# Mixture-of-experts tiles: the expert weights fetched anew for every tile into fixed places, without the copy on ACT

## What was changed

Every tile now fetches its own expert's 384 KB, whether or not the tile before used the same expert, into the place of its number in the turn (8 fixed places, in the same memory as the ring before). PE reads these places itself and waits for the load's semaphore. The copy on ACT, its 4 places and its semaphore go; a place is loaded again once the down matmul of the tile 8 earlier is done (`ty_ok`), where before it was once ACT had copied that tile's weights. ACT no longer reads registers in each turn, SP reads two of them for each tile instead of four, and two rows of the tile table (first tile of its expert, place in the ring) are not computed. Tiles beyond those in use fetch the last expert's weights.

```diff
@@ -44,7 +44,6 @@
 ROW = 274
 SLOTCOL, WCOL, DESTCOL = 256, 262, 268
 PICK = 4
-NSTAGE = 4
 CAP = P + T
 TILES = E + (T * TOPK - E) // P + 1
 RING = 8
@@ -217,27 +216,22 @@
         start_e = sb("start_e", [P, E])
         ended = sb("ended", [P, 2, E])
         own = sb("own", [P, 2, E])
-        used_t = sb("used_t", [P, 2, E])
-        used_e = sb("used_e", [P, E])
         tinfo = sb("tinfo", [P, 6 + NROWS, 2])
         wqk_flat = wqk_sb[:, :, :].rearrange("p c f -> p (c f)")
         diag = [wqk_flat[:, 0:NROWS * P].rearrange("p (k t) -> p k t", k=NROWS),
                 wqk_flat[:, NROWS * P:NROWS * TILES].rearrange("p (k t) -> p k t", k=NROWS)]
         treg = tsb[0:1, :, :].bitcast(I32)
-        tturn = sb("tturn", [P, 2])
         tslot = sb("tslot", [P, 2 * P])
         tfirst = sb("tfirst", [P, 2 * P])
         sgu_sb = sb("sgu_sb", [P, KC, 2 * ISH])
         sdown_sb = sb("sdown_sb", [P, ISH // P, D])
 
-        w_ring = flat[:, at:at + RING * WROW]
+        w_t = [flat[:, at + i * WROW:at + (i + 1) * WROW] for i in range(RING)]
         assert RING * WROW <= 2 * H * S
         moe_at = taken[0]
         x_all = carve(RING * ROW).rearrange("p (j r) -> p j r", j=RING)
         x_t = [x_all[:, j, :] for j in range(RING)]
         y_t = [carve(D) for _ in range(RING)]
-        stage = [flat[:, i * WROW:(i + 1) * WROW] for i in range(NSTAGE)]
-        assert NSTAGE * WROW <= at
         xT_t = [carve(KC * P) for _ in range(2)]
         PT += [flat[:, moe_at + i * QT * S:moe_at + (i + 1) * QT * S].rearrange("p (k q) -> p k q", k=QT)
                for i in range(NPT - 2)]
@@ -428,10 +421,10 @@
             with eng.Fori(1, TILES // RING) as g:
                 turn(g, True)
 
-        TOPS = (E * CAP - P, 1, (RING - 1) * WROW, (E - 1) * P)
+        TOPS = (E * CAP - P, (E - 1) * P)
 
         def tile_row(k):
-            return (pS[0], pT[0], pS[0], pT[0], pF[0])[k - START][:, 0 if k < FRESH or k == EROW else 2 * P:]
+            return (pS[0], pT[0], pS[0])[k - START][:, 2 * P if k == EROW else 0:]
 
         def tile_values(engine, k, first, n):
             return nc.values_load_multi_w_load_instructions(
@@ -542,36 +535,35 @@
             def load_rows(first, j):
                 sp.dma_start(x_t[j], xs[bass.ds(first, P), :]).then_inc(x_in[j // PICK], 16)
 
-            def load_weights(row, fresh, slot, j):
-
-                sp.dma_start(w_ring[:, bass.ds(slot, WROW)], experts[bass.ds(row, P), :],
-                             cond=fresh, bounds_check="skip_entire_dma").then_inc(w_in[j], 16)
+            def load_weights(row, j):
+
+                sp.dma_start(w_t[j], experts[bass.ds(row, P), :]).then_inc(w_in[j], 16)
 
             def load_turn(g):
 
-                first, fresh, slot, row = (tile_values(mybir.EngineType.SP, k, g * RING, RING) for k in range(4))
+                first, row = (tile_values(mybir.EngineType.SP, k, g * RING, RING) for k in range(2))
                 for j in range(RING):
                     t = g * RING + j
                     sp.wait_ge(tT_ok, t - RING + 1)
                     apart(sp)
                     sp.wait_ge(tw_ok, (g - 1) * RING + (j // PICK + 1) * PICK)
                     load_rows(first[j], j)
-                    sp.wait_ge(staged_ok, t - RING + 1)
+                    sp.wait_ge(ty_ok, t - RING + 1)
                     apart(sp)
-                    load_weights(row[j], fresh[j], slot[j], j)
+                    load_weights(row[j], j)
 
             sp.wait_ge(treg_ok, 1)
             sp.wait_ge(sT_ok, B * H)
-            first, fresh, slot, row = (tile_values(mybir.EngineType.SP, k, 0, RING) for k in range(4))
+            first, row = (tile_values(mybir.EngineType.SP, k, 0, RING) for k in range(2))
             for j in range(AHEAD):
-                load_weights(row[j], fresh[j], slot[j], j)
+                load_weights(row[j], j)
             sp.wait_ge(pad_out, NPAD * 16)
             for i in range(2):
                 sp.wait_ge(scat_ok[i], B // 2 * QT * TOPK * 16)
             for j in range(RING):
                 load_rows(first[j], j)
                 if j >= AHEAD:
-                    load_weights(row[j], fresh[j], slot[j], j)
+                    load_weights(row[j], j)
             with sp.Fori(1, TILES // RING) as g:
                 load_turn(g)
 
@@ -828,20 +820,11 @@
             for n in range(SHN):
                 shared_silu(n, n % 2)
 
-            def stage_weights(t, j, g, rep, slot):
-                act.wait_ge(w_in[j], (g + 1) * 16)
-                if rep >= NSTAGE:
-                    act.wait_ge(ty_ok, t - NSTAGE + 1)
-                act.activation(stage[j % NSTAGE], w_ring[:, bass.ds(slot, WROW)], ACT.Copy).then_inc(staged_ok, 1)
-
             def turn(g, steady):
-                slots = tile_values(mybir.EngineType.Activation, 2, g * RING, RING)
                 for j in range(RING):
-                    stage_weights(g * RING + j, j, g, RING if steady else j, slots[j])
                     if steady or j >= 1:
                         silu(g * RING + j - 1, (j - 1) % 2, RING if steady else j - 1)
 
-            act.wait_ge(treg_ok, 1)
             turns(act, turn)
             silu(TILES - 1, (TILES - 1) % 2, RING)
             for n in range(SHN, NT):
@@ -1172,25 +1155,16 @@
             dve.tensor_tensor(own[:, :, :], by_tile(start_e[:, :]), of_tile, ALU.is_le)
             tab.link(dve.tensor_tensor(ended[:, :, :], by_tile(end_e[:, :]), of_tile, ALU.is_le))
             dve.tensor_reduce(tinfo[:, 0, :], ended[:, :, :], AX_X, ALU.add)
-            dve.tensor_scalar(used_e[:, :], nt_e[:, :], 0.0, None, ALU.is_gt)
             tab.link(dve.tensor_tensor(own[:, :, :], own[:, :, :], ended[:, :, :], ALU.subtract))
-            tab.link(dve.tensor_tensor(used_t[:, :, :], ended[:, :, :], by_tile(used_e[:, :]), ALU.mult))
             dve.tensor_tensor(ended[:, :, :], ended[:, :, :], by_tile(nt_e[:, :]), ALU.mult)
             tab.link(dve.tensor_tensor(own[:, :, :], own[:, :, :], by_tile(run[:, :]), ALU.mult))
             dve.tensor_reduce(tinfo[:, 1, :], ended[:, :, :], AX_X, ALU.add)
-            dve.tensor_reduce(tinfo[:, WSLOT, :], used_t[:, :, :], AX_X, ALU.add)
             tab.link(dve.tensor_reduce(tinfo[:, 2, :], own[:, :, :], AX_X, ALU.add))
 
             dve.tensor_scalar(tinfo[:, 3, :], tinfo[:, 0, :], float(E - 1), float(CAP), ALU.min, ALU.mult)
             tab.link(dve.tensor_tensor(tinfo[:, 4, :], tile_no, tinfo[:, 1, :], ALU.subtract))
             dve.tensor_scalar(tinfo[:, 5, :], tinfo[:, 2, :], float(-P), None, ALU.add)
             dve.tensor_scalar(tinfo[:, EROW, :], tinfo[:, 0, :], float(E - 1), float(P), ALU.min, ALU.mult)
-            dve.tensor_scalar(tturn[:, :], tinfo[:, WSLOT, :], 0.5 - RING / 2, 1.0 / RING, ALU.add, ALU.mult)
-            tab.link(dve.tensor_scalar(tinfo[:, FRESH, :], tinfo[:, 4, :], 0.0, None, ALU.is_equal))
-            tab.link(dve.tensor_scalar(tturn[:, :], tturn[:, :], ROUND, -ROUND, ALU.add, ALU.add))
-            tab.link(dve.scalar_tensor_tensor(tinfo[:, WSLOT, :], tturn[:, :], float(-RING), tinfo[:, WSLOT, :],
-                                              ALU.mult, ALU.add))
-            dve.tensor_scalar(tinfo[:, WSLOT, :], tinfo[:, WSLOT, :], float(WROW), None, ALU.mult)
             tab.link(dve.tensor_scalar(tinfo[:, 4, :], tinfo[:, 4, :], float(P), None, ALU.mult))
             tab.link(dve.tensor_tensor(tinfo[:, START, :], tinfo[:, 4, :], tinfo[:, 5, :], ALU.min))
             for k, of in ((START, START), (START + 1, 4)):
@@ -1203,7 +1177,7 @@
             ins.then_inc(diag_ok, 1)
             shared_gated(1, 1)
             dve.wait_ge(rows_of_tiles_ok, 1)
-            for k, row in enumerate((START, FRESH, WSLOT, EROW)):
+            for k, row in enumerate((START, EROW)):
                 ins = dve.tensor_copy(treg[:, k, 0:TILES], tile_row(row)[0:1, 0:TILES])
             ins.then_inc(treg_ok, 1)
             tab.link(dve.tensor_scalar(tslot[:, 0:TILES], tile_row(START)[:, 0:TILES], part_f[:, 2:3], None, ALU.add))
@@ -1492,13 +1466,13 @@
                 ins.then_inc(tT_ok, 1)
 
             def gate_up(t, j, g, rep):
-                pe.wait_ge(staged_ok, t + 1)
+                pe.wait_ge(w_in[j], (g + 1) * 16)
                 pe.wait_ge(tx_ok, t + 1)
                 if rep >= 2:
                     pe.wait_ge(th_ok, t - 1)
                 for w in range(2):
                     for c in range(KC):
-                        ins = pe.matmul(pT[j % 2][:, w * P:(w + 1) * P], stage[j % NSTAGE][:, c * 2 * P + w * P:c * 2 * P + (w + 1) * P],
+                        ins = pe.matmul(pT[j % 2][:, w * P:(w + 1) * P], w_t[j][:, c * 2 * P + w * P:c * 2 * P + (w + 1) * P],
                                         xT_t[j % 2][:, c * P:(c + 1) * P], start=(c == 0), stop=(c == KC - 1))
                 ins.then_inc(tg_ok, 1)
 
@@ -1506,7 +1480,7 @@
                 pe.wait_ge(th_ok, t + 1)
                 if rep >= 2:
                     pe.wait_ge(te_ok, t - 1)
```

(7 more changed lines are left out.)

## What the kernel has to compute

```python
def _moe_forward(hidden_states, gate_w, gate_bias, eg_w, eu_w, ed_w, sg_w, su_w, sd_w):
    ...
    scores = jax.nn.sigmoid(logits) + gate_bias
    ...
    topk_w, topk_i = lax.top_k(masked_scores, K)
    ...
    h = jax.nn.silu(jnp.einsum('th,eih->eti', x, eg_w)) * jnp.einsum('th,eih->eti', x, eu_w)
    routed = jnp.einsum('eti,ehi,te->th', h, ed_w, comb)
    return (shared + routed).reshape(B, S, H)
```

## Where the time went without the edit

| | |
|---|---|
| time, median of 3 runs (range) | 907.31 us (900.58 to 909.28) |
| profiled execution: time, span | 906.26 us, 904.4 us |
| PE / DVE / ACT / POOL busy over the span | 64% / 67% / 46% / 39% |
| DMA queue q1 (SP), packets' share of 16 engines | 45.7%, 116.31 MB |
| DMA queue q0 (POOL's scatters) | 12.2%, 38.65 MB |
| loads of rows, loads of weights issued in the tile loop | 160, 160 (most of the latter skipped by their condition) |

### Profiler output for the unedited kernel

How to read it: one execution, slowest core, us unless ns; L and a number is a source line. 1 busy time by engine, 2 the same in 40 slices (tenths; PEclk the granted TensorE clock), 3 DMA queues, 4 the chain that set the end, 5 groups by cost and what they waited for, 6 DMA issues and landing times.

```text
span 904.4 us, 16337 instructions
## 1 busy us (share of the span) xinstructions
PE 581.8 (64%) x3876; PEld 448.4 (50%) x3876; DVE 609.7 (67%) x1665; ACT 417.5 (46%) x705; POOL 354.4 (39%) x378
## 2 busy tenths in 40 slices
PE   0000000046687878877877745999999999999983
PEld 0000000033354544545444335888888888888882
DVE  8169999805537677686866557466766666667578
ACT  0247677123455463545553420455555655555410
POOL 6792000011120363443633527255555555555500
PEclk9999999986798797969797655999999999999997
DMA  9999999064753644716264102556576565555396
GB/s 335 271 345 402 410 428 380 10 94 102 144 71 105 78 103 70 108 51 95 88 96 137 63 35 109 156 169 183 168 220 199 157 204 162 150 166 152 101 392 258
DMA packets 73435, 157.50 MB, mean 174 GB/s; under 512 B 11512, under 2 KB 55338, under 8 KB 69146
## 3 DMA queue, kind: packets, MB, share of 16 engines
q1 hardware_dynamic: 57396, 116.31, 45.7%
q0 software_dynamic: 13824, 38.65, 12.2%
q10 hardware_dynamic: 2176, 2.10, 0.7%
HBM read 156.22 MB, written 45.56 MB: 223 GB/s over the span
## 4 chain that ended last, share of the span: by engine, by line
PE 45%; DVE 27%; issue 10%; ACT 6%; DMA 4%; SPq 4%; POOL 3%; ACTq 1%; DVEq 0%; POOLq 0%
PE pT L1501 17%; DVE ring L899 10%; PE pF L1509 6%; PE pS L1491 3%; DMA ring<-in_table 3%; PE pF L1422 3%; PE pC L1385 2%; ACT ring L835 2%; PE pF L1448 2%; SPq L470 2%; DVE nmax L999 2%; PE pF L1306 2%; DVE ring L1292 2%; DMA ring<-parts 1%; POOL xs L660 1%
## 5 line engine op out<-in xcount | busy, mean ns | idle before, releaser
L702 POOL DMA_INDIRECT ys<-ring x160 | 153.4, 959 | 136.6 <-DVE ring L1249 70.6
L1501 PE MATMUL pT<-ring 128*128 128x128 f32 x1280 | 173.9, 279 | 16.8 <-ACT ring L835 11.8
L1501 PEld LDWEIGHTS pT<-ring 128*128 128x128 f32 x1280 | 155.3, 191 | 28.9 <-ACT ring L835 19.7
L999 DVE TENSOR_REDUCE nmax<-pS 128x2 f32<-128x512 f32 x128 | 86.8, 689 | 97.4 <-PE pS L1325 91.8
L835 ACT ACTIVATE ring<-ring 128x768 f32 x160 | 134.0, 838 | 19.2 <-PE pF L1509 16.3
L899 DVE TENSOR_TENSOR ring<-ring 128x3072 f32<-128x3072 f32 x29 | 107.2, 3698 | 30.4 <-ACT ring L718 27.9
L660 POOL DMA_INDIRECT xs<-x,slot_u x96 | 94.0, 980 | 66.7 <-DVE slot_u L1138 40.2
L718 ACT ACTIVATE ring<-ring 128x3072 f32<-128x3072 f32 x30 | 82.9, 2763 | 74.9 <-DMA ring<-in_table 74.9
L1256 DVE TENSOR_TENSOR ring<-ring,pT 128x128 f32<-128x128 f32 x160 | 45.7, 285 | 78.2 <-ACT ring L820 78.2
L1509 PE MATMUL pF<-ring 128*128 128x256 f32 x320 | 95.7, 381 | 0.3 <-DVE ring L1256 0.3
L1306 PE MATMUL pF<-ident,ring 128*128 128x128 f32 x64 | 13.0, 337 | 126.0 <-ACT ring L752 122.7
(11 more groups left out here) (237 smaller groups left out, 997.2 us busy)
## 6 DMA issues: line engine op xcount, KB each, us to landing
ring<-in_experts SPq DMA_DIRECT2D x160, 384.0 KB
ring<-in_table SPq DMA_DIRECT2D x30, 1536.0 KB, 12.1
ring<-xs SPq DMA_DIRECT2D x160, 137.0 KB
ring<-parts SPq DMA_DIRECT2D x96, 128.0 KB, 5.4
ring<-ys SPq DMA_DIRECT2D x8, 1536.0 KB, 19.4
xs<-padrow SPq DMA_DIRECT2D x4, 2192.0 KB, 10.0
ring<-in_table SPq DMA_DIRECT2D x2, 1280.0 KB, 7.7
ys<-ring POOLq DMA_INDIRECT x160
```

The source lines that it names most:

```text
L702: pool.indirect_dma_start(ys, bass.IndirectOffsetOnAxis(row_u[:, j:j + 1], 0), y_t[j], None)\
L999: dve.tensor_reduce(nmax[:, i, :], pS[i % 2][:, :].rearrange("p (t k) -> p t k", t=QT), AX_X, ALU.max, negate=True).then_inc(max_ok, 1)
L1501: ins = pe.matmul(pT[j % 2][:, w * P:(w + 1) * P], stage[j % NSTAGE][:, c * 2 * P + w * P:c * 2 * P + (w + 1) * P], xT_t[j % 2][:, c * P:( ...
```

## Measured

The edit cost 4.0% of the run time.

The changed kernel takes 943.94 us (median of 4 runs, 936.88 to 947.75) against 908.29 us before (4 runs, 900.58 to 910.0): a ratio of 1.040, 95% interval 1.032 to 1.048. It is slower, by about 36 us. The profiled execution took 936.88 us with a span of 935.0 us, 30.6 us longer than the span of before.

A forecast was written before the change was run, and what follows sets the result against it. The prediction took DMA to bound the tile loop at 1.98 us a tile against PE's 1.73; 0.25 us more for each of 160 tiles gave 40 us, less some for better packing: 940 us, range 912 to 962.

The forecast's parts named there:

- step on ACT's copy: Tile loop: PE's 10.7 us of recorded waits for ACT's copy made removal worth some 14 us over 160 tiles, if nothing else changed.
- PE set the pace before: Tile loop of the kernel before, 600 to 840 us: PE busy for 225.34 of 240 us, 1.73 us a tile.
- The price of a tile: Tile loop, DMA engines: 1.03 us for 384 KB of weights plus 0.95 us for rows and results, 1.98 us a tile.
- The idea that full engines pack better: Tile loop, other side: at 400 GB/s and more DMA needs 1.65 us a tile, PE stays bound, about 897 us.
- The discount: Whole kernel: some of the 40 us loss taken off, as saturated engines may pack better than the shares add up.
- the shorter table work: Tile table: the shorter work on it saves a microsecond or two.
- The lead: Weight places in the tile loop: freed only after the down matmul, they still leave about six tiles of lead.

## Looking back

### Why the prediction was right, and where a term of it was not

The prediction said 940 us, slower, because fetching 384 KB for every tile takes the tile loop from PE's pace to that of the DMA engines. That came true: 943.94 us against 908.29, a ratio of 1.040. Its step on ACT's copy did not hold.

**The main cause is the DMA engines' time.** From 600 to 840 us their share rose from 0.59 to 0.98, with 341 GB/s in place of 174, and a tile went from 1.73 to 1.94 us. When each load of weights was cut to 16 of 128 partitions (48 KB), with every wait and the whole order left alone, the kernel took 898.24 us, and PE was busy again for 229.22 of 240 us (206.62 with full loads). And with full loads for every tile, but ACT's copy and the early release of the places as in the kernel before, it took 932.42 us, 27 us more than the 905.56 us of the kernel before, timed beside it.

**PE set the pace before: right.** PE was busy for 225.34 of 240 us there, at a DMA share of 0.59. With the 48 KB loads the loop goes back to 1.69 us a tile.

**The price of a tile, forecast at 1.98 us of the engines' time: right, a little high.** The forecast read it from the shares of a loop that didn't fill the engines: 1.03 us for 384 KB of weights, 0.95 us for rows and results. Measured, the sum is 1.91 us, from the two queues' shares of 0.810 and 0.170, and a tile took 1.94 us. SP's queue took 0.387 x 240 us for 139 loads of rows and about 11 of weights before, and 0.810 x 240 us for 123 and 122 after; the two together give 0.59 us for rows and 0.99 us for weights, with 0.33 us for the results beside them. So the shares added up within 4% in this kernel. The idea that full engines pack better, up to the 427 GB/s of the scan, did not come true: they moved 341 GB/s. The scan's loads are 1536 KB each; here packets of rows, weights and results are mixed, and which of these differences matters was not tried.

The Trainium skill, page "DMA: Bandwidth & Descriptors", section "Where 436 GB/s comes from", says that about 358 GB/s of a core's share of HBM binds a transfer between HBM and SBUF. The 341 GB/s of the loop would fit that, but this kernel's scan, which reads HBM into SBUF, moved 431 GB/s at a share of 1.01, and when each load of weights brought only 96 of 128 partitions the engines were full at 293 GB/s; so the figure is not the bound here.

**That the number came so close is in part luck.** The sum gave 40 us, and something was taken off for a better packing that did not come. The discount stood in for a price that was a little high, 1.98 us against the 1.94 us that a tile took, and for a loop that started 3.3 us earlier (at 572.8 in place of 576.1 us), where the shorter table work had been put at a microsecond or two. The measured parts are 0.21 us for each of 159 tiles, 34 us, less those 3.3 us: the 30.6 us between the two profiled spans.

**What the copy on ACT was worth, forecast at some 14 us if PE stayed the bound: wrong.** With 48 KB loads the kernel took 898.67 us with the copy and 898.24 us without it. Without it that is 7 us less than the kernel before (905.56 us beside it), about half of the 14, but the copy had no part in it that these runs can tell. The step that failed was to read 10.7 us of recorded waits for ACT's copy as time to be had by taking the copy away. With the copy gone PE waited 10.8 us in the same window for DVE's copy of the transposed rows. ACT had room for the copy: its waits for PE's gate and up matmuls were 91.4 us of the 240 with it and 198.5 us without. Nor is it the copy's length alone that makes the waits: with 48 KB loads and the same copy only 1.1 us of them were left, and PE's pace went from 1.73 to 1.70 us a tile. That kernel is 0.8% faster than the kernel before (ratio 0.9919, interval 0.9881 to 0.9957), some 3 us by the earlier start of its loop and some 4 us by its pace. It differs from the kernel before in the conditional loads, the ring by expert, the registers that ACT and SP read for it and the table rows; which of them gives that was not tried. In the changed kernel no gain shows, as DMA sets the pace.

**The lead, called sufficient with six tiles: right in effect, not in detail.** The forecast was that six tiles of lead remain when a place comes free only after the down matmul. PE did come to wait, not for weights but, once in 8 tiles, for the last rows of the first four, which land 5 to 6 us after their issue: 22.9 us in the window. But a release of the places before the matmuls, with the copy put back, took that wait away and left 932.42 us and a share of 0.99: the waits moved to the scattered results and to ACT. With the release late again, and the copy kept, it was 935.43 us. A wait that ends last isn't by that the cause: here the engines behind it were full. The 8.5 to 11.5 us between these two and the 943.94 us of the changed kernel stay open; it was timed apart from them, and the intervals overlap.

### What to carry to other kernels

Before a load is made unconditional to save a copy, add up the engines' time a tile by queue (share x window / tiles) and set it against the pace of the bounding engine: here 0.95 us for rows and results plus about 1 us for weights, against 1.73 us of PE's pace, decided the matter. To remove a copy from an engine that is idle for about 40% of the time (ACT, busy for 140.32 of 240 us) bought nothing here: PE then waited about as long for its other input, DVE's copy of the rows. And when the traffic is to be cut, cut it along the columns and keep all partitions: 288 KB as 576 columns gave 919 us, as 96 partitions 933 us.

### What the runs showed of the hardware that had not been expected

A load to 96 partitions took the DMA engines nearly as long as one to 128: 1.53 us a tile of SP's queue, rows included, against 1.58 us. It landed after 5.4 us (5.6 us for 128), at a share of 1.00 and 293 GB/s, while the same 288 KB spread over 128 partitions landed after 3.6 us and the loop moved 312 GB/s at a share of 0.95.

PE's clock also fell twice in the window of 240 us, each time within 2 us after it had stood still for 2 us, waiting for rows. The first time, in the changed kernel, PE had waited from 693.8 to 695.8 us:

```profile
693.00:695.00 2.00, 0.75 (x5) 0.35 (x4) 0.84 (x3) 0.28 (x1) 0.96 (x1) 1.00 1.02 369
695.00:697.00 2.00, 1.24 (x10) 1.12 (x11) 0.42 (x1) 0.00 (x0) 0.96 (x1) 1.00 1.04 403
697.00:699.00 2.00, 2.00 (x12) 1.77 (x11) 1.18 (x5) 0.28 (x1) 0.00 (x0) 0.58 1.03 401
699.00:701.00 2.00, 2.00 (x10) 1.71 (x10) 1.03 (x5) 0.28 (x1) 0.96 (x1) 0.57 1.00 349
701.00:703.00 2.00, 2.00 (x18) 1.90 (x18) 1.39 (x5) 0.28 (x1) 0.82 (x1) 1.00 0.58 189
```

The granted clock is 1.00 (2.4 GHz) in the rows up to 697 us; the next two show 0.58 and 0.57, which mix the two levels, as from 698 to 700 us alone it is 0.50 (1.2 GHz); then it returns. The second fall, at 776 us, follows a wait of 1.98 us. A wait of 2.05 us that ended at 728.2 us was followed by none. Two of the six stretches of 40 us show 0.96 for these falls, where the kernel before had 1.00 throughout. PE was busy without a break for some 4 us at the low clock, and the DMA share, still 1.03 and 1.00 in these rows, dropped to 0.58 in the one after them; that the fall brought this about is likely, but not shown. What the two falls cost in all was not tried; with the share at 0.98 over the window it is at most a small part of the loss.
